# Query-by-state products of a causal linear attention grouped by token half, apart from the masked blocks

**Profiler page.** The page is one execution under the profiler, slowest core; times in us unless marked ns, Lnnn a source line. Parts: engine busy times, 40 slices in busy tenths (PEclk is TensorE's granted clock), DMA queues, the critical chain, the costliest instruction groups (busy, mean ns, idle before and its releaser), DMA issues.

```text
span 1011.4 us, 19563 instructions
## 1 busy us (share of the span) xinstructions
PE 928.5 (92%) x6686; PEld 746.3 (74%) x6687; DVE 591.8 (59%) x1365; ACT 318.6 (32%) x634; POOL 360.7 (36%) x451
## 2 busy tenths in 40 slices
PE   3899998999999999999999889998999999999996
PEld 3578777877987887788779689998995555555553
DVE  5366676677667676766676445733533555555554
ACT  3043234233423432442334144433441111111110
POOL 3041232333233222413341330570104665666553
PEclk9589999999999999999999979998999999999998
DMA  7021231121313121312222122699403222222221
GB/s 187 13 42 33 85 74 32 50 67 31 73 41 73 31 65 49 70 33 53 61 42 43 43 84 73 172 176 244 159 32 94 84 83 83 86 86 83 83 82 39
DMA packets 67708, 76.72 MB, mean 76 GB/s; under 512 B 9873, under 2 KB 53586, under 8 KB 67666
## 3 DMA queue, kind: packets, MB, share of 16 engines
q1 hardware_dynamic: 59682, 55.64, 22.7%
q0 software_dynamic: 7984, 20.53, 7.0%
HBM read 45.79 MB, written 21.96 MB: 67 GB/s over the span
## 4 chain that ended last, share of the span: by engine, by line
PE 53%; issue 15%; DVE 12%; POOL 11%; ACT 3%; DMA 3%; SPq 1%; DVEq 0%; POOLq 0%; ACTq 0%
PE bank L1183 10%; PE bank L1185 9%; PE bank L1184 9%; PE bank L1207 6%; PE bank L1227 4%; PE bank L1230 4%; POOL x2b L494 3%; PE bank L1248 3%; PE bank L1484 2%; DMA x3t<-scratch_xt 2%; DVE st L822 2%; PE bank L1256 2%; POOL hh L499 2%; POOL sx L499 1%; DVE xm L1145 1%
## 5 line engine op out<-in xcount | busy, mean ns | idle before, releaser
L1484 PE MATMUL bank<-ew,qt 128*128 x312 | 140.6, 594 | 0.8 <-ACT qt L684 0.6
L822 DVE TENSOR_TENSOR st<-bank,cs 128x512 f32<-128x512 f32 x128 | 83.3, 683 | 38.4 <-PE bank L1207 38.4
L1484 PEld LDWEIGHTS bank<-ew,qt 128*128 128x128 f32 x312 | 56.4, 191 | 57.1 <-issue 57.1
L1183 PE MATMUL bank<-y2t_hi,w_hi 128*128 128x256 f32 x256 | 77.8, 304 | 12.7 <-DVE y2t_lo L863 12.7
L1183 PE MATMUL bank<-sx_hi,sgu_hi 128*128 128x256 f32 x256 | 75.1, 293 | 11.1 <-DVE act_x L990 8.6
L428 POOL TENSOR_TENSOR ve_a<-mv_a,eps_i 128x2 f32<-128x2 f32 x16 | 3.1, 196 | 223.3 <-DVE mv_a L723 223.3
L1501 PEld LDWEIGHTS bank<-ew,st 128*128 128x128 f32 x312 | 59.3, 193 | 30.9 <-issue 24.5
L451 POOL TENSOR_TENSOR ht_lo<-ht_x,ht_hi 128x512 fp32r<-128x512 f32 x64 | 81.6, 1307 | 0.5 <-ACT ht_hi L609 0.4
L1501 PE MATMUL bank<-ew,st 128*128 x312 | 75.9, 387 | 3.5 <-DVE st L1116 3.5
L1183 PE MATMUL bank<-w_hi,ht_hi 128*128 128x256 f32 x256 | 78.5, 306 | 0.0
L1207 PE MATMUL bank<-qx,kt_hi 64*128 64x512 f32 x256 | 59.4, 460 | 18.2 <-DVE st L822 13.7
(11 more groups left out here) (208 smaller groups left out, 2428.7 us busy)
## 6 DMA issues: line engine op xcount, KB each, us to landing
qx<-q_hl SPq DMA_DIRECT2D x128, 64.0 KB, 2.4
xin<-in_L_attn_inputs SPq DMA_DIRECT2D x16, 256.0 KB, 2.7
xr<-in_L_attn_inputs SPq DMA_DIRECT2D x16, 256.0 KB, 3.2
scratch_hy<-hh SPq DMA_DIRECT2D x16, 256.0 KB, 2.2
scratch_xn<-xm SPq DMA_DIRECT2D x16, 256.0 KB, 2.6
scratch_xt<-x3t SPq DMA_DIRECT2D x16, 256.0 KB, 3.1
scratch_hy<-xin SPq DMA_DIRECT2D x16, 256.0 KB, 3.6
ew<-in_L_ffn_rt_gate SPq DMA_DIRECT2D x8, 512.0 KB, 11.1
```

What stands on the lines that cost most here:

```text
L822: nc.vector.tensor_tensor(st[j % 4][:, :, :], (S0, S1)[j % 2][:, :].rearrange("p (h n) -> p h n", h=G), causal.rearrange("p (a n) -> p a n ...
L1183: mm(dst, a[0], b[0], start=start, stop=False)
L1484: ins = mm(bank[2 * par + a][:, :], xst[par][:, c, :], w[:, c, :], start=(c == 0), stop=(c == KC - 1))
```

**Old kernel.**

| | before |
|---|---|
| median of the runs, us | 1005.92 (1000.53 to 1007.52) |
| profiled execution: time, span, us | 1013.14, 1011.4 |
| mean granted TensorE clock | 0.968 |
| busy: TensorE matmul, VectorE, ScalarE, GpSimd | 92%, 59%, 32%, 36% |
| one step of the loop, from one turn of z2 to the next, us from the start | 302.70 to 337.43 |
| chain that ended last, by engine | PE 53%, issue 15%, DVE 12%, POOL 11%, ACT 3%, DMA 3% |

**Computes.**

```python
phi_q = jax.nn.relu(q) + KERNEL_EPS
phi_k = jax.nn.relu(k) + KERNEL_EPS
kv = jnp.cumsum(jnp.einsum('bshm,bshd->bshmd', phi_k, v), axis=1)
num = jnp.einsum('bshm,bshmd->bshd', phi_q, kv)
den = jnp.einsum('bshm,bshm->bsh', phi_q, jnp.cumsum(phi_k, axis=1))
attn = num / den[..., None]
attn_out = jnp.einsum('bshm,hmd->bsd', attn, wo)
x = attn_out + inputs
y = layer_norm(x, ln2_scale, ln2_bias)
x = x + jax.nn.gelu(y @ w1 + b1) @ w2 + b2
# then: x3 = layernorm(x), h = x0 + x3, xm = layernorm(h), router logits = xm @ gate_w
```

**Change tried.** On TensorE, the query-by-state products leave attend and become a function of their own, carried, with four products of one half in a row; only the first of them sets the start flag. The first four run right behind the first state update of the step, the other four behind the second pair of blocks. attend now handles two blocks of value products. Between the scores stand one pair of blocks and one other piece of work each: the second update, carried of half 1, and the transposes of half 0 (otr). Half 0 now uses bank Y and half 1 bank X, so the MLP's second product (w2_first, in X) waits for the copy of half 1, where it waited for that of half 0. The turn of xm and the logits stand further back. On ScalarE both copies stand ahead of the copy of x3t. On VectorE the statistics of h are in one piece ahead of mask 4, xm comes behind mask 7 instead of ahead of mask 6, and the copy of the logits comes behind both norms and att_lo.

```diff
@@ ScalarE @@
-                    nc.scalar.activation(ot[u][:, :, :].rearrange("p a n -> p (a n)"), (X, Y)[u][:, :],
+                    nc.scalar.activation(ot[u][:, :, :].rearrange("p a n -> p (a n)"), (Y, X)[u][:, :],
...
                 if f:
                     o_copy(0)
+                    o_copy(1)
                 if b:
                     act.wait_ge(s_["pe_x3t"], k - 2 + 1)
...
                 if f:
-                    o_copy(1)
@@ VectorE @@
-                ENDS = (2, 3, 4, 6)
+                ENDS = (2, 4)
...
                     elif n == 1:
                         cb.settle()
-                        raw_stats(cb, "h", hh[par])
-                    elif n == 2:
-                        mean_var(cb, "h")
+                        stats(cb, "h", hh[par])
                     else:
                         end_xm(cb, k - 2, i - 1, par)
...
                         if j in ENDS:
                             end(ENDS.index(j))
                         mask(k, j)
+                    end(2)
                     state(k, 1)
                     if ahead and late(k, 1):
                         in_z(ca, k + 1, 1 - par)
                     norm(k, 0)
                     if ahead and late(k, 1):
                         in_norm(ca, k + 1, 1 - par)
+                    norm(k, 1)
+                    lo(att_l, two(R1), att_h, "att_done", k + 1, "al_done")
                     if b:
                         keep_logits()
-                    norm(k, 1)
-                    lo(att_l, two(R1), att_h, "att_done", k + 1, "al_done")
@@ TensorE @@
-            def attend(k, j, b):
...
+            def carried(k, u, b):
+
+                o = (Y, X)[u]
+                pe.wait_ge(s_["qt_done"], k + 1)
+                pe.wait_ge(s_["state"], 2 * (2 * k + u)) if late(k, 1) or u else pe.wait_ge(s_["pool_c"], 4)
+                if late(k, 1):
+                    pe.wait_ge(s_["o_done"], 2 * k - 1 + u)
+                if u and b:
+                    pe.wait_ge(s_["lny"], 14 * (k - 2) + 1)
+                for q in range(4):
+                    g = q // 2
+                    mm(o[:, q * P:(q + 1) * P], sx[u][:, g, 4 * (q % 2):4 * (q % 2) + 4, :].rearrange("p h n -> p (h n)"),
+                       tile(qt, g, u), start=(q == 0), stop=False, skip_group_check=True)
+
+            def attend(k, i):
+
+                for j in (2 * i, 2 * i + 1):
+                    u, q = divmod(j, 4)
+                    o = (Y, X)[u]
+                    pe.wait_ge(s_["masks"], 8 * k + j + 1)
+                    for h in range(G):
+                        ins = mm(o[h * VW:(h + 1) * VW, q * P:(q + 1) * P], vx[:, u, 4 * q + h, :], st[j % 4][:, h, :],
+                                 start=False, stop=True, skip_group_check=True)
+                    ins.then_inc(s_["pe_av"], 1)
...
                     update(k, 0, b)
+                    carried(k, 0, b)
...
                     score(k, 1)
-                    attend(k, 0, b)
-                    attend(k, 1, b)
+                    attend(k, 0)
+                    update(k, 1, b)
                     score(k, 2)
-                    attend(k, 2, b)
-                    attend(k, 3, b)
-                    update(k, 1, b)
+                    attend(k, 1)
+                    carried(k, 1, b)
                     score(k, 3)
-                    attend(k, 4, b)
-                    attend(k, 5, b)
-                    if b:
-                        x3_turn()
-                    attend(k, 6, b)
-                    attend(k, 7, b)
+                    attend(k, 2)
+                    otr(k, 0, m)
+                    attend(k, 3)
...
-                if f:
-                    otr(k, 0, m)
                 if m:
                     if f:
-                        pe.wait_ge(s_["o_done"], 2 * k + 1)
+                        pe.wait_ge(s_["o_done"], 2 * k + 2)
...
                     w2_first(k, range(4 if f else 8))
+                if f and b:
+                    x3_turn()
                 if f:
                     otr(k, 1, m)
-                if f and b:
-                    pe.wait_ge(s_["state"], 4 * k + 3)
-                    logits()
                 if m:
                     if f:
                         w2_first(k, range(4, 8))
                     else:
                         w2_part(1, range(TAIL))
+                if f and b:
+                    pe.wait_ge(s_["state"], 4 * k + 3)
+                    logits()
```

More of the change, by code:

```diff
@@ L932, in step @@
                 if not f:
-                    for n in range(4):
+                    for n in range(3):
                         end(n)
```

**After the run.**

| | before | after |
|---|---|---|
| median of the runs, us | 1006.72 (1000.53 to 1008.50, 4 runs) | 974.82 (971.83 to 975.44, 4 runs) |
| profiled execution, span, us | 1011.4 | 970.0 |
| mean granted TensorE clock | 0.968 | 0.981 |

A forecast was written before the change was run, and what follows sets the result against it. TensorE was taken to set the pace in attention steps of about 34.7 us; terms summed to -1.6 us a step, counted as 1.0 to 1.2 over about 14 steps, 14 to 17 us: 991 us, 8 in 10 between 982 and 1002.

The forecast's parts named there:

- the first four products: TensorE, attention step: four state products (4 x 0.41 us) move into the gap behind the first state update, -1.6 us a step.
- the wait for ScalarE's copy: TensorE behind the last value product: idles until ScalarE has copied the second token half, 0.60 us and latencies, +0.8 us.
- the waits for masks: TensorE between scores: masks two and three run back to back, update and products fill the waits, -0.4 us a step.
- the second four products: TensorE, attention stretch: the other four state products stay there, but in a row, -0.7 us a step.
- time for VectorE's chain: VectorE: xm behind the masks delays state and normalisation, +0.3 us; saving of 1.6 us then counted as 1.0 to 1.2.
- the two deductions: VectorE: +0.3 us a step for xm within the sum, then 1.6 us cut to 1.0 to 1.2, its chain nearly as long.
- The number of steps: Whole kernel: the saving of 1.0 to 1.2 us counts over about 14 full steps, giving 14 to 17 us.
- The slower end of the forecast: VectorE: xm holds back norm, turn and output product by 2 us a step beyond the saving, about 1018 us.

**Why the prediction was wrong: direction right, size missed by half.**

**Main cause of the gain.** The query-by-state products (128x128 float32) no longer alternate with the value products (tiles 32 columns wide). With every part of the change kept, but the state products put back singly ahead of their value products, the kernel took 1007.5 us, no different from before (ratio 1.0015, 0.9994 to 1.0035); the changed kernel takes 974.8 us. With the products four in a row, but the first four taken out of the gap behind the first update (where TensorE waits for an input of the MLP), it took 986.0 us. So of the 32.7 us between 1007.5 and 974.8, about 21.5 us come from putting four state products and two blocks of value products in a row, and 11.2 us from the gap. Step by step: 34.94, then 33.61, then 32.89 us. The granted clock does not explain the gain: over the twelve steps measured it is 1.00 in both kernels. Single products also set the start flag of the accumulation each for itself again, and no run separates that from their place.

**Why alternation is dear.** One state product with its switch took 0.41 us, four in a row 1.09 us; one block of value products took 0.36 us, two in a row 0.57 us. Taken as a fixed part for each group and a part for each product, these give about 0.18 us fixed for a group of state products ((4 x 0.41 - 1.09) / 3) and 0.15 us for one of value products (2 x 0.36 - 0.57), estimates from those rows. The Trainium skill, TensorEngine Tiling (Array Packing), section Key Properties, says that changing the tiling mode drains TensorE, where changing only the tile does not. The trace agrees in the times: the fixed part appears at a change of form, and not between two blocks of value products that follow each other. The four transposes, whose flags did not change, show it too: 0.59 us between two rows of value products (298.60 to 299.19), and 0.42 us where only one neighbour was of the other form (323.94 to 324.36).

**Terms that held.** The forecast put the first four products, 1.64 us, into the gap, and there the wait of 0.88 us is gone and the next product starts no later than before (1.60 us behind the first update, 1.59 us before). It put the wait for ScalarE's copy ahead of the MLP's second product at 0.8 us; it measured 0.72 us. For the waits for masks it took 0.4 us off; they fell by 0.33 us (0.57 and 0.40 to 0.24 and 0.40). For the second four products it took 0.7 us off; it was 0.55 us (1.64 less 1.09).

**Terms that were missed.** First, the value products gain too, as two blocks now follow each other: 4 x (0.72 - 0.57) = 0.6 us, which stood nowhere in the sum. Second, and the other way, the transposes set between two pairs and the last pair behind them cost more. The measured saving of 1.94 us (15.27 to 13.33 us from the second score to the turn of av) is 0.46 us less than the other terms give (1.64 + 0.55 + 0.33 + 0.6 - 0.72 = 2.40). It is read directly: 0.17 us more for the transposes (0.59 against 0.42), 0.24 us for the last pair, which runs 0.81 us to its end ahead of the wait for the copy, where a pair with work behind it takes 0.57 us to the start of that work, and about 0.1 us for the logits, told next; small differences the other way make up the rest.

**The step that failed.** The forecast took off time for VectorE's chain (masks, xm, state, normalisation) twice: 0.3 us a step within the sum, which so came to 1.6 us, and then another 0.4 to 0.6 us, down to 1.0 to 1.2, since that chain is nearly as long as TensorE's work. The chain cost about 0.1 us: it ends at 305.41, TensorE starts the turn of av at 305.47 without a recorded wait, and only the logits ahead of it take 0.91 us instead of 0.81. They take 0.81 us ahead of the same turn in the three experiments with longer steps. The step fell by 1.91 us over twelve steps (34.80 to 32.89), so the forecast counted little more than half of it. Without the two deductions its own terms give 1.94 us a step (1.64 + 0.7 + 0.4 - 0.8). That this is so near the measured 1.91 us is partly luck, since the two missed terms, 0.6 and 0.46 us, nearly cancel. Nearly as long is not longer, and a chain that ends in time costs almost nothing.

The number of steps matters less. Fourteen were counted, and the fourteen behind the first are shorter by 26.0 us in the traces (61.18 to 546.25 us before, 52.65 to 511.68 us after). The other 6 us of the 31.9 by the medians lie in the first step and behind the start of the last one, where the traces do not separate them from differences between executions. The slower end of the forecast, with xm holding back the chain by 2 us a step beyond what is saved, did not come. Its price was also added up wrongly: 2 us in each of 14 steps is 28 us, which from 1006 gives 1034 us and not 1018.

**What the rest of the change is worth.** The rest of the change brings nothing by itself: with single products and all else kept the kernel took 1007.5 us, beside 1005.5 us for the kernel before. The second update fills a wait of 0.57 us for a mask, but the new wait for ScalarE's copy costs 0.72 us; what the place of xm alone does with single products was not measured. Together with the grouping, the new place of xm is needed: with xm alone put back ahead of mask 6 the kernel took 995.0 us, 20.2 us more than 974.8. Single products had hidden xm; once TensorE got faster there, the masks became the end of the line, and TensorE waited 0.66 and 0.17 us for the last two. These waits are about 10 of the 17.8 us that the twelve steps lost (0.8 us each). The other 8 us are the granted clock, which fell to 0.50 for a short stretch in five of the twelve steps and made each of them about 1.5 us longer; it does not fall in these steps of the kernel before or of the changed kernel. Each fall came right behind these waits and the wait for ScalarE's copy. That they cause it is likely, but steps with the same waits and no fall stand beside these, and no run changes the waits alone.

xm itself takes 2.31 us for two instructions that take 0.73 us elsewhere (z, in the same step), while GpSimd works through its four instructions for ht_lo (296.55 to 301.59). The overlap with GpSimd makes the difference, as another trace shows: with the first four products behind the second score, the first instruction of xm takes 1.45 us beside ht_lo, and the second, which starts at 307.73 when ht_lo has just ended (307.66), takes 0.40 us. The Trainium skill, SBUF — State Buffer, section SBUF: two separate sides, calls the port pair that VectorE and GpSimd share an exclusive lock, which a VectorE instruction takes in a two-port mode or with two SBUF inputs, and which is held for a whole instruction. These times fit that; in which mode xm runs the traces do not show.

**The profiles differ by more than the times.** The spans differ by 41.4 us and the medians by 31.9 us. The profiled execution before took 1013.14 us, 6.4 us above its median, and the one after took 971.83 us, 3.0 us below. Step 0 shows a part of this: before, its granted clock stays at 0.50 until 55 us, and the step takes 41.3 us; with the same old order of TensorE in step 0 of the changed kernel, the clock averaged 0.90 between 35 and 45 us, the step took 36.2 us and the whole kernel 974.0 us. So about 5 us of the trace's difference seem to belong to that one execution and not to the change. Why the clock came back late there stays open.

**What to carry to other kernels.**

Count the changes of tile form on TensorE, and not only the products: small products of two forms that alternate pay an estimated 0.15 to 0.18 us at every change here, and putting like with like pays twice where one group can also move into a wait. When that makes an engine faster, look at once at what it used to hide: here VectorE's xm had to move, or 20 of 32 us would have been lost, and nearly half of that through the granted clock, which no list of waits shows. And take time off a forecast for a neighbouring chain only if its end, reckoned from the rows, lies behind the point where it is wanted.

**What the runs showed of the hardware that was not expected.**

Two blocks of value products in a row take 0.57 us, less than twice the 0.36 us of one. Short waits of TensorE can go with a lower clock: with xm ahead of mask 6, the granted clock fell from 1.00 (2.4 GHz) to 0.50 (1.2 GHz) in five of twelve steps, each time right behind three waits of some 0.7, 0.2 and 0.7 us with products between them.

In one execution of the kernel before, the granted clock stood at 0.50 from 26 to 54 us, while with the same order of work on TensorE in step 0 it was at 1.00 from 38 us on in another; TensorE did scores and single products before it rose there. A difference of traces in the first 60 us of this kernel is therefore no measure of a change.

One instruction of xm, 128x256 in float32, took 1.45 us on VectorE beside GpSimd's ht_lo and 0.40 us just behind it.
